# Layer 2 linear attention: the output projection as three products of rounded parts, later in the PE order

## Chip, core and metric

The kernel runs on one core of a Trainium2 chip. The metric is the device time of one execution in microseconds. PE is TensorE (matrix products), PEld its weight loads, DVE VectorE, ACT ScalarE, POOL GpSimd, and SP the engine that issues most transfers.

## What is computed

The program is four layers, each a normalisation, an attention and a feed-forward part. The change touches the attention of layer 2 alone. Cut to it:

```python
q, k, v = to_heads(x @ Wq), to_heads(x @ Wk), to_heads(x @ Wv)     # 16 heads, 64 / 64 / 128 wide
s = clip(to_heads(x @ Ws), -32, 32)
o = _chunk_abc(q, k, v, s)            # two gated running sums with a softmax between them
g = x @ Wg                            # 16 heads, 128 wide
o = o * rsqrt(mean(o * o, axis=-1) + EPS) * g_norm_weight
o = o * (g * sigmoid(g))
return o.reshape(b, t, VALUE_DIM) @ Wo     # the output projection, 2048 -> 256
```

All inputs and the output are float32. x is 4 batches of 512 tokens and 256 channels.

## The kernel before

`layer2_abc` works in 32 units. A unit is one batch and one pair of heads. Eight units share one of two weight slots in turn (four batches each), so eight units make a round and there are four rounds; rounds 1 and 2 run as a loop on every engine. The units are numbered 0 to 31 here, and `k` is the number within a round.

A product in rounded parts is `split_matmul`: a float32 operand is held as a rounded part (`hi`) and the rest (`lo`), and three products are added, hi times hi, hi times lo and lo times hi (the stationary operand named first). The projections q, k, s, v and g are made so, the output projection is not: it multiplies the float32 `oT` by the float32 `w_o`.

Each engine has its own written order of work, and semaphores tie them. On PE a unit `u` runs: `scores`, `chunk_sums`, the projections s, q, k of the next unit, `ok`, v0 of the next unit, `turn_out(u-1)` (it transposes the gated output of the unit before into the PSUM tile `pde`), v1, `emit(u-1)` (the output projection, into the PSUM tile `pab`), g0, `turn_w`, g1, `weights`, three transposes, `ov`. Each of v0, v1, g0 and g1 is twelve products 256 columns wide. `emit` makes eight products, for four token tiles and two heads. `weights` writes `pab` too, so it waits until DVE has added the projection to x (`y_added`).

On ACT, `emit` (L1134) copies `pde` to `oT`, scaled by `g_norm_weight`. On DVE a unit has one long stretch: masks (L1201), sums (L1210, L1224), the gated output (L1239), a scan (L1187) and a reciprocal (L1189) for the next unit, then the logits of this unit (L1263 to L1265), their sum (L1270), the weights `wt` (L1274), which `turn_w` transposes, and the addition to x (L1245).

The weights of a slot arrive by SP (`AbcWeights.load`). For the slot that is free ACT writes the rounded part (L1104) at the end of unit k = 1 and of unit k = 5 (not in the last round), and POOL the rest (`rest_of_weights`, L879) right after, in the unit that follows; that happens seven times. The first slot is split in the stage before (`split`, L761 and L755), where DVE (L771) also makes the rest of x. `w_o` is loaded apart and is not split.

Of the kernel before, what the change touches and what calls it, by code (L numbers as in the profile page):

```python
# [20 lines left out]
F32 = mybir.dt.float32  # L21
ALU = mybir.AluOpType
ACT = mybir.ActivationFunctionType
AX = mybir.AxisListType

P = 128
B, T, D = 4, 512, 256
# [92 lines left out]
def in_chunks(w):  # L120

    if len(w.shape) == 1:
        return w.rearrange("(c p) -> p c", p=P)
    return w.rearrange("(c p) n -> p c n", p=P)
# [590 lines left out]
class AbcWeights:  # L715


    def __init__(self, st, dram):
        self.dram, self.PV = dram, 2 * P
        self.WQ, self.WC = 3 * DC * P, 3 * DC * P + 2 * DC * self.PV  # L720
        self.raw, self.parts = st.sb("w_raw", [P, 2, self.WC]), st.sb_parts("w", [P, 2, self.WC])
        self.o = st.sb("w_o", [P, 2, 2, D])
        self.arrived, self.hi_ready, self.split = [st.sem("w0_in"), st.sem("w1_in")], st.sem("w_hi"), st.sem("w_split")

    def qks(self, t, slot):
# [1 line left out]

    def vg(self, t, slot):
        return t[:, slot, self.WQ:self.WC].rearrange("p (k c n) -> p k c n", k=2, c=DC)

    def load(self, sp, slot, hp):
        for k, n in enumerate(("Ws", "Wq", "Wk")):
            sp.dma_start(self.qks(self.raw, slot)[:, k, :, :],
                         in_chunks(self.dram["L2_attn_" + n])[:, :, bass.ds(hp * P, P)]
                         ).then_inc(self.arrived[slot], 16)
        for k, n in enumerate(("Wv", "Wg")):
            sp.dma_start(self.vg(self.raw, slot)[:, k, :, :],
                         in_chunks(self.dram["L2_attn_" + n])[:, :, bass.ds(hp * self.PV, self.PV)]
                         ).then_inc(self.arrived[slot], 16)
        sp.dma_start(self.o[:, slot, :, :], in_chunks(self.dram["L2_attn_Wo"])[:, bass.ds(hp * 2, 2), :]  # L740
                     ).then_inc(self.arrived[slot], 16)

    def load_first(self, sp):
# [30 lines left out]
def layer2_abc(nc, st, core, dram, a, w):  # L774
# [17 lines left out]
    HP, DK, DV, NCH = 8, 64, 128, TB  # L792
# [1 line left out]
    PER = 2 * B  # L794
    ROUNDS = HP // 2
    ones = st.sb("ones", [P, T])
    w_raw, w_in_parts, w_o, w_qks, w_vg, load = w.raw, w.parts, w.o, w.qks, w.vg, w.load
    gnorm = st.sb("gnorm", [P, 1])
    qT, kT, eT = (st.sb(n, [P, 2, T]) for n in ("qT", "kT", "eT"))
    rT = st.sb("rT", [P, T])  # L800
# [8 lines left out]
    on, gr = (st.sb(n, [P, 2, NCH, DV]) for n in ("on", "gr"))  # L809
    sq = on  # L810
    ms, rstd = st.sb("ms", [P, 8]), st.sb("rstd", [P, 8])
    oT = st.sb("oT", [P, 2, T])

    ring = [st.ps(f"ring{k}", [P, T]) for k in range(3)]
    pab = st.ps("pab", [P, 2, T])
# [1 line left out]
    pde = st.ps("pde", [P, 2, T])  # L817
# [1 line left out]
             "c_ready r_ready v_copied tanh_ready gate_ready k_turned e_turned r_turned k_tok_ready e_tok_ready "  # L819
             "r_tok_ready scores_ready sm_ready hk_sums hk_step ok_ready hv_sums hv_step zeros logit_step ex_ready "  # L820
             "er_ready den_step wt_ready w_turned wT_ready am_sums am_ready ov_ready sq_ready ms_step rstd_ready "
             "gr_ready on_ready o_turned oT_ready y_ready y_added").split()
    s = {n: sem(n) for n in names}
    w_in, w_hi, w_split = w.arrived, w.hi_ready, w.split

# [34 lines left out]
    with nc.Block() as block:  # L860
# [42 lines left out]
        def _(pe):  # L903
# [94 lines left out]
            def emit(u, k):  # L998
                slot = (k // B) % 2
                pe.wait_ge(s["oT_ready"], u + 1)  # L1000
                for t in range(NCH):
                    for h in range(2):
                        cols = oT[:, h, :].rearrange("d (g q p) -> d g p q", q=P, p=2)[:, t // 2, t % 2, :]
                        ins = pe.matmul(pyy[:, t, :], cols, w_o[:, slot, h, :], start=(h == 0), stop=(h == 1))  # L1004
                ins.then_inc(s["y_ready"], 1)

            def ok(u, k):
# [59 lines left out]
            def unit(u, k, first, last):  # L1067
                kn = (k + 1) % PER

                def project(steps):  # L1070
                    if not last:
                        part(steps, u + 1, kn)

                scores(u, k)
                chunk_sums(u, k)
                project("s q k")
                ok(u, k)
                project("v0")
                if not first:
                    turn_out(u - 1)  # L1080
                project("v1")
                if not first:

                    emit(u - 1, (k - 1) % PER)
                project("g0")
                turn_w(u)
                project("g1")
                weights(u, k)
                project("kt et rt")
                ov(u, k)  # L1090
# [6 lines left out]
        @block.scalar  # L1097
        def _(act):
            act.preload_act_table(ACT.Exp)
            act.wait_ge(s["once_in"], 16)  # L1100

            def split_weights(slot, loads):
                act.wait_ge(w_in[slot], loads)
                act.activation(w_in_parts.hi[:, slot, :], w_raw[:, slot, :], ACT.Copy).then_inc(w_hi, B)  # L1104

            def copy(ready, n, out, in_, done, **kw):
                act.wait_ge(s[ready], n)
                act.activation(out, in_, ACT.Copy, **kw).then_inc(s[done], 1)

            def project_q(u, k):  # L1110
                copy("q_ready", u + 1, qT[:, k % 2], bank("q")[:], "q_copied", scale=DK ** -0.5)

            def project_e(u, k):
                act.wait_ge(s["s_clipped"], u + 1)
                act.activation(eT[:, k % 2], eT[:, k % 2], ACT.Exp).then_inc(s["e_ready"], 1)

            def project_v(u, k, half):
                copy("v_ready", 2 * u + half + 1, v[:, k % 2, 2 * half:2 * half + 2],
                     bank(f"v{half}")[:].rearrange("t (c v) -> t c v", v=PV), "v_copied")

            def project_g(u, k, half):

                act.wait_ge(s["g_ready"], 2 * u + half + 1)
                act.activation(th[:, 2 * half:2 * half + 2], bank(f"g{half}")[:].rearrange("t (c v) -> t c v", v=PV),
                               ACT.Tanh, scale=0.5).then_inc(s["tanh_ready"], 1)

            def project_turned(u, k, names):
                for x, dst, n in (("kt", k_tok, "k"), ("et", e_tok, "e"), ("rt", r_tok, "r")):
                    if x in names:
                        copy(n + "_turned", u + 1, dst[:, k % 2], chunks(bank(x)[:]), n + "_tok_ready")  # L1130

            def emit(u):
                act.wait_ge(s["o_turned"], u + 1)
                act.activation(oT[:], pde[:], ACT.Copy, scale=gnorm[:, 0:1]).then_inc(s["oT_ready"], 1)  # L1134

            def unit(u, k, first, last):
                n, kn = u + 1, (k + 1) % PER
                if not last:
                    project_e(n, kn)
                    project_q(n, kn)  # L1140
                    project_v(n, kn, 0)
                if not first:
                    emit(u - 1)
                if not last:
                    project_v(n, kn, 1)
                act.wait_ge(s["logit_step"], 3 * (u + 1))
                act.activation(ex[:], lg[:], ACT.Exp).then_inc(s["ex_ready"], 1)  # L1147
                if not last:
                    project_g(n, kn, 0)
                copy("w_turned", u + 1, wT[:], pc[:], "wT_ready")  # L1150
                if not last:
                    project_g(n, kn, 1)
                    project_turned(n, kn, ("kt", "et", "rt"))
                act.wait_ge(s["ov_ready"], u + 1)
                act.activation(sq[:], pov, ACT.Square).then_inc(s["sq_ready"], 1)  # L1155
                if split_in(u, k) and not (k == 5 and last_round(u)):

                    split_weights(*split_in(u, k))

            project_e(0, 0)  # L1160
            project_q(0, 0)
            project_v(0, 0, 0)
            project_v(0, 0, 1)
            project_g(0, 0, 0)
            project_g(0, 0, 1)
            project_turned(0, 0, ("kt", "et", "rt"))
            rounds(act, unit)
            emit(HP * B - 1)

        @block.vector  # L1170
        def _(dve):
# [65 lines left out]
            def gated(u):  # L1237
                dve.wait_ge(s["gr_ready"], u + 1)
                dve.tensor_tensor(on[:], pov, gr[:], ALU.mult).then_inc(s["on_ready"], 1)  # L1239

            def emit(u, k):
                dve.wait_ge(s["y_ready"], u + 1)
                b = k % B
                x = core.x[:, 4 * b:4 * b + 4, :]
                dve.tensor_tensor(x, pyy, x, ALU.add).then_inc(s["y_added"], 1)  # L1245

            def unit(u, k, first, last):
# [8 lines left out]
                if not last:  # L1256
# [8 lines left out]
                do(dve.tensor_tensor(heads8(lg[:]), heads8(lg[:]), mx[:].unsqueeze(2).to_broadcast([P, 8, DK]),  # L1265
                                     ALU.subtract))
                do.close()
                dve.wait_ge(s["ex_ready"], u + 1)
                do = Steps(dve, s["den_step"], 2 * u, 2)
                do(dve.reduce_sum(den[:], heads8(ex[:]), AX.X))  # L1270
# [17 lines left out]
            project_g(0, 0, 1)  # L1288
            rounds(dve, unit)
            gated(HP * B - 1)  # L1290
            emit(HP * B - 1, PER - 1)


# [1838 lines left out]
```

## Time and profile before

| | |
|---|---|
| runs | 2517.26, 2521.18, 2522.17 us, median 2521.18 us |
| the profiled execution | 2518.28 us, its span 2516.6 us |
| layer 2 attention within it, first product to last addition | 729 to 1594 us |
| PE busy over the span | 2002.5 us (80%) |
| DVE, ACT, POOL busy | 1359.4 us (54%), 736.1 us (29%), 643.2 us (26%) |
| mean granted TensorE clock | 0.873 of full speed |

The span runs from the first to the last instruction; the 1.7 us beside it lie around it. Busy shares are averages over stages that have different limits. In the forty slices of the page PE stands at 9 tenths or more in nearly all slices between 760 and 1550 us, with the granted clock at 9 tenths or more, and DVE at 7 to 8 tenths. Float32 products appear in the trace as two records each: L1004 has 512 records for 32 times 8 products.

### The profile page before, as it was taken

Reading aid. Unit: us, or ns where it says so; the run is one execution under the profiler, and the core shown is the slowest. Engines: PE = TensorE matmul, PEld = TensorE weight load, DVE = VectorE, ACT = ScalarE, POOL = GpSimd, SP = SyncE. Lnnn points to the kernel's source line nnn. Section 1 sums busy time; section 2 is a strip of 40 time slices with the busy share of each in tenths; the row PEclk is TensorE's granted clock in tenths of the full one; section 3 lists DMA queues with packets and bytes.
Section 4 is the critical chain, followed back from the end, with each engine's and each line's share of the span. In section 5 each row is a group of like instructions: output and inputs, shape, how many; then the busy total and the mean of one; then the engine's idle time right before and its main releaser. Section 6 shows DMA issues by size and latency. Waiting matters only on the chain. (4 is left out here: it accounts for less than half of the span.)

```text
span 2516.6 us, 36742 instructions
## 1 busy us (share of the span) xinstructions
PE 2002.5 (80%) x13156; PEld 1575.2 (63%) x13156; DVE 1359.4 (54%) x2712; ACT 736.1 (29%) x1400; POOL 643.2 (26%) x707
## 2 busy tenths in 40 slices
PE   3951297998049999999999999699977974999991
PEld 2530286665048889888898888345556863656660
DVE  3254533444357776776767776466643774322222
ACT  2131032443033333333333332215533222322220
POOL 0001174444712221222212221352232100600004
PEclk8775557998579999999999999799997995999995
DMA  6406223442310000000000000000001005111113
GB/s 208 171 4 195 88 82 105 134 133 91 104 47 1 20 1 20 1 20 21 1 20 1 20 1 1 28 1 2 2 1 45 7 27 191 67 32 45 44 42 107
DMA packets 108462, 134.11 MB, mean 53 GB/s; under 512 B 14668, under 2 KB 84104, under 8 KB 107784
## 3 DMA queue, kind: packets, MB, share of 16 engines
q1 hardware_dynamic: 99080, 106.69, 13.3%
q0 software_dynamic: 9216, 25.18, 3.1%
q8 instruction: 108, 1.77, 0.3%
q14 instruction: 58, 0.48, 0.1%
HBM read 81.49 MB, written 50.33 MB: 52 GB/s over the span
## 5 line engine op out<-in xcount | busy, mean ns | idle before, releaser
L105 PE MATMUL a_ring<-a_w_hi,l_xnT_hi 128*128 128x256 f32 x512 | 157.9, 308 | 0.0
L263 PE MATMUL n_turned<-consts,xn 128*128 128x128 f32 x128 | 24.8, 380 | 160.6 <-DVE xn L245 160.6
L105 PE MATMUL a_ring<-a_w_hi,l_xnT_lo 128*128 128x256 f32 x512 | 144.8, 283 | 0.0
L105 PE MATMUL a_ring<-a_w_lo,l_xnT_hi 128*128 128x256 f32 x512 | 144.6, 282 | 0.0
L889 POOL TENSOR_TENSOR a_rstd<-a_ms,consts 128x8 f32<-128x8 f32 x32 | 52.4, 1637 | 351.1 <-DVE a_ms L1234 351.1
L2195 POOL DMA_INDIRECT l_slots_in<-xn,f_row_of x96 | 107.8, 1123 | 66.9 <-DVE f_row_of L2352 38.0
L263 PEld LDWEIGHTS n_turned<-consts,xn 128*128 128x128 f32 x128 | 23.1, 204 | 162.5 <-DVE xn L245 161.7
L1004 PE MATMUL a_pab<-a_w_o,a_oT 128*128 128x256 f32 x512 | 120.4, 389 | 2.4 <-ACT a_oT L1134 2.4
L886 POOL TENSOR_TENSOR a_wt<-a_ex,a_r_tok 128x512 f32<-128x512 f32 x32 | 40.9, 1277 | 316.1 <-ACT a_ex L1147 316.1
L2429 PE MATMUL f_pgu<-f_gate_up_w,f_xT 128*128 x384 | 107.4, 403 | 3.4 <-ACT f_xT L2484 2.0
L2540 DVE TENSOR_TENSOR f_gu<-f_pgu,f_bias 128x256 f32<-128x256 f32 x96 | 40.8, 425 | 127.2 <-PE f_pgu L2429 107.3
L1189 DVE RECIPROCAL a_rT<-a_rT 128x512 f32<-128x512 f32 x32 | 107.3, 3353 | 1.1
L1004 PEld LDWEIGHTS a_pab<-a_w_o,a_oT 128*128 128x128 f32 x512 | 99.8, 200 | 12.8 <-ACT a_oT L1134 3.0
L105 PE MATMUL a_ring<-l_xnT_hi,a_w_hi 128*128 128x512 f32 x192 | 83.4, 435 | 25.9 <-DVE a_hv L1210 13.4
L1447 PE MATMUL b_ring<-b_keys,b_qm 32*128 32x128 f32 (+2 forms) x896 | 91.1, 339 | 14.8 <-DVE b_nm L1648 9.4
L2625 POOL DMA_INDIRECT f_back<-l_slots_out,f_row_of x32 | 30.4, 949 | 280.2 <-DMA l_slots_out<-f_yb 270.8
L1233 DVE TENSOR_REDUCE a_ms<-a_on 128x8 f32<-128x1024 f32 x32 | 39.1, 1221 | 112.7 <-ACT a_on L1155 112.7
L1604 ACT ACTIVATE b_work<-b_ring 128x1024 f32<-128x1024 f32 (+1 forms) x96 | 81.1, 881 | 62.1 <-PE b_ring L1454 61.2
L105 PEld LDWEIGHTS a_ring<-a_w_lo,l_xnT_hi 128*128 128x128 f32 x512 | 98.0, 191 | 0.8
L2736 DVE COPY f_hT<-f_ph 128x512 f32<-128x512 f32 x40 | 27.7, 692 | 130.9 <-PE f_ph L2666 130.9
L105 PEld LDWEIGHTS a_ring<-a_w_hi,l_xnT_hi 128*128 128x128 f32 x512 | 97.7, 191 | 0.6
L105 PEld LDWEIGHTS a_ring<-a_w_hi,l_xnT_lo 128*128 128x128 f32 x512 | 97.7, 191 | 0.0
(434 smaller groups left out, 5565.3 us busy)
## 6 DMA issues: line engine op xcount, KB each, us to landing
f_xb<-l_slots_in SPq DMA_DIRECT2D x136, 128.0 KB, 2.1
l_slots_out<-f_yb SPq DMA_DIRECT2D x136, 128.0 KB, 1.7
l_slots_in<-l_zeros SPq DMA_DIRECT2D x4, 3072.0 KB, 23.5
l_slots_in<-l_zeros SPq DMA_DIRECT2D x4, 1280.0 KB, 14.7
f_down_w<-L_ffn_w_down_dram SPq DMA_DIRECT2D x1, 4096.0 KB, 22.9
f_gate_w<-L_ffn_w_dram SPq DMA_DIRECT2D x2, 2048.0 KB, 10.4
f_up_w<-L_ffn_w_dram SPq DMA_DIRECT2D x2, 2048.0 KB, 18.6
f_down_w<-L_ffn_wo_dram SPq DMA_DIRECT2D x4, 1024.0 KB, 14.7
```

What stands on the lines that cost most here:

```text
L105: ins = pe.matmul(out, a, b, start=start and k == 0, stop=stop and k == 2, **kw)
L263: ins = pe.transpose(turned[:, t % SLOTS, c * P:(c + 1) * P], row_of(t)[:, c * P:(c + 1) * P], core.ident)
L886: pool.tensor_tensor(wt[:], ex[:], r_tok[:, k % 2], ALU.mult).then_inc(s["er_ready"], 1)
L889: pool.tensor_tensor(rstd[:], ms[:], core.consts[:, C_HALF:C_HALF + 8], ALU.pow).then_inc(s["rstd_ready"], 1)
L1004: ins = pe.matmul(pyy[:, t, :], cols, w_o[:, slot, h, :], start=(h == 0), stop=(h == 1))
L1189: dve.reciprocal(rT[:], rT[:]).then_inc(s["r_ready"], 1)
L1233: do(dve.reduce_sum(ms[:], sq[:].rearrange("t h c v -> t (h c) v"), AX.X))
L1447: return pe.matmul(ps[:, i, at:at + k1 - k0], qm[strip(j), p, c, b * T + q * P:b * T + (q + 1) * P], keys[strip(j), p, c, b * T + k0:b * T ...
L1604: act.activation(probs[:, g % 2, 2 * pair:2 * pair + 2, T_AT[k]:T_AT[k] + w], slot["t", g, pair, k][:, :, 0:w], ACT.Exp).then_inc(s["exp_r ...
L2195: pool.indirect_dma_start(self.xs[:, :], bass.IndirectOffsetOnAxis(ap=self.row_of[:, k, t:t + 1], axis=0), core.xn[:, t, :], None).then_in ...
L2429: ins = pe.matmul(pgu[:, b % 2, 0:2 * I], xT[:, b % 2, c, :], r.gate_up[:, bass.ds(e, 1), c, :, :], start=(c == 0), stop=(c == DC - 1))
L2540: dve.tensor_tensor(gu[:, b % RH].rearrange("p k i -> p (k i)"), pgu[:, b % 2, 0:2 * I], r.bias[:, bass.ds(e, 1), :, :].rearrange("p e k i ...
```

## The change

`Wo` is loaded behind the other weights of its slot in one tile, so that the rounded part and the rest of it are made with theirs: each split on ACT and POOL is 2304 columns wide instead of 1792. ACT writes the rounded part of `oT`, and a new step on DVE, `rest_of_o`, writes the rest. It stands after the third logit step and ahead of the sum of the exponentials. `emit` on PE makes 24 products of parts instead of 8 of float32, and stands behind g0 instead of ahead of it.

```diff
@@ AbcWeights
-        self.raw, self.parts = st.sb("w_raw", [P, 2, self.WC]), st.sb_parts("w", [P, 2, self.WC])
-        self.o = st.sb("w_o", [P, 2, 2, D])
+        self.WA = self.WC + 2 * D
+        self.raw, self.parts = st.sb("w_raw", [P, 2, self.WA]), st.sb_parts("w", [P, 2, self.WA])
+    def out(self, t, slot):
+        return t[:, slot, self.WC:self.WA].rearrange("p (h n) -> p h n", h=2)
-        sp.dma_start(self.o[:, slot, :, :], in_chunks(self.dram["L2_attn_Wo"])[:, bass.ds(hp * 2, 2), :]
+        sp.dma_start(self.out(self.raw, slot), in_chunks(self.dram["L2_attn_Wo"])[:, bass.ds(hp * 2, 2), :]
@@ layer2_abc
-    oT = st.sb("oT", [P, 2, T])
+    oT = st.sb_parts("oT", [P, 2, T])
@@ PE, emit
-                        cols = oT[:, h, :].rearrange("d (g q p) -> d g p q", q=P, p=2)[:, t // 2, t % 2, :]
-                        ins = pe.matmul(pyy[:, t, :], cols, w_o[:, slot, h, :], start=(h == 0), stop=(h == 1))
+                        cols = oT.view(lambda x: x[:, h, :].rearrange("d (g q p) -> d g p q", q=P, p=2)
+                                       [:, t // 2, t % 2, :])
+                        ins = split_matmul(pe, pyy[:, t, :], cols, w_in_parts.view(lambda x: w.out(x, slot)[:, h, :]),
+                                           start=(h == 0), stop=(h == 1))
@@ PE, unit
                 project("v1")
+                project("g0")
                 if not first:
                     emit(u - 1, (k - 1) % PER)
-                project("g0")
                 turn_w(u)
@@ ACT, emit
-                act.activation(oT[:], pde[:], ACT.Copy, scale=gnorm[:, 0:1]).then_inc(s["oT_ready"], 1)
+                act.activation(oT.hi[:], pde[:], ACT.Copy, scale=gnorm[:, 0:1]).then_inc(s["oT_hi_ready"], 1)
@@ DVE
+            def rest_of_o(u):
+                dve.wait_ge(s["oT_hi_ready"], u + 1)
+                dve.scalar_tensor_tensor(out=oT.lo[:], in0=pde[:], scalar=gnorm[:, 0:1], in1=oT.hi[:].bitcast(F32),
+                                         op0=ALU.mult, op1=ALU.subtract).then_inc(s["oT_ready"], 1)
@@ DVE, unit, behind the third logit step
+                if not first:
+                    rest_of_o(u - 1)
                 dve.wait_ge(s["ex_ready"], u + 1)
@@ DVE, after the last unit
             gated(HP * B - 1)
+            rest_of_o(HP * B - 1)
             emit(HP * B - 1, PER - 1)
```

On PE, in a unit, the end of v1 (`ring1`), the projection (`pab`) and the start of g0 (`ring2`) stand so before:

```order
L105 MATMUL a2_ring1<-a2_w_lo,l2_xnT_hi 128x256
L105 MATMUL a2_ring1<-a2_w_hi,l2_xnT_lo 128x256
L1004 MATMUL a2_pab<-a2_w_o,a2_oT 128x256 x8
L105 MATMUL a2_ring2<-a2_w_hi,l2_xnT_hi 128x256
L105 MATMUL a2_ring2<-a2_w_lo,l2_xnT_hi 128x256
```

And now the end of g0 and the first of the 24 products:

```order
L105 MATMUL a2_ring2<-a2_w_lo,l2_xnT_hi 128x256
L105 MATMUL a2_ring2<-a2_w_hi,l2_xnT_lo 128x256
L105 MATMUL a2_pab<-a2_w_hi,a2_oT_hi 128x256
L105 MATMUL a2_pab<-a2_w_lo,a2_oT_hi 128x256
L105 MATMUL a2_pab<-a2_w_hi,a2_oT_lo 128x256
```

The projection has moved behind g0, directly ahead of `turn_w`. On DVE, in a unit inside the loop, from the scan (shown with the operation's short name) to the addition to x, before:

```order
L1187 SCALAR_TENSOR_TENSOR a_rT<-a_ones,a_eT 128x512
L1189 RECIPROCAL a_rT<-a_rT 128x512
L1263 TENSOR_TENSOR a_lg<-a_pc,a_r_tok 128x512
L1264 TENSOR_REDUCE a_mx<-a_lg 128x8
L1265 TENSOR_TENSOR a_lg<-a_lg,a_mx 128x512
L1270 TENSOR_REDUCE a_den<-a_ex 128x8
L1271 RECIPROCAL a_den<-a_den 128x8
L1274 TENSOR_TENSOR a_wt<-a_wt,a_den 128x512
L1245 TENSOR_TENSOR x<-a_pab,x 128x1024
```

And now, with the line numbers of the changed kernel:

```order
L1192 SCALAR_TENSOR_TENSOR a_rT<-a_ones,a_eT 128x512
L1194 RECIPROCAL a_rT<-a_rT 128x512
L1273 TENSOR_TENSOR a_lg<-a_pc,a_r_tok 128x512
L1274 TENSOR_REDUCE a_mx<-a_lg 128x8
L1275 TENSOR_TENSOR a_lg<-a_lg,a_mx 128x512
L1248 SCALAR_TENSOR_TENSOR a_oT_lo<-a_pde,a_gnorm,a_oT_hi 128x1024
L1282 TENSOR_REDUCE a_den<-a_ex 128x8
L1283 RECIPROCAL a_den<-a_den 128x8
L1286 TENSOR_TENSOR a_wt<-a_wt,a_den 128x512
L1255 TENSOR_TENSOR x<-a_pab,x 128x1024
```

The new step is the one row more; nothing else on DVE has moved against the rest.

## Rows read from the trace of the kernel before

**Rows 1.** Page, costliest groups: count | busy us, mean ns | idle before, releaser.
```profile
L1004 PE MATMUL a_pab<-a_w_o,a_oT 128*128 128x256 f32 x512 | 120.4, 389 | 2.4 <-ACT a_oT L1134 2.4
```

**Rows 2.** Windows, one unit: us, busy of each engine (instructions), PEclk, DMA, GB/s.
```profile
1398.90:1424.70 25.80, 25.42 (x208) 23.16 (x208) 18.93 (x30) 8.64 (x14) 4.82 (x3) 1.00 0.00 1
```

**Rows 3.** Timeline, ACT copy of three units: start, us, engine, line, operation, [idle <-releaser].
```profile
1410.24 1.12 ACT L1134 ACTIVATE a_oT<-a_pde,a_gnorm 128x1024 f32<-128x1024 f32 x1 [0.28 <-PE a_pde L995]
...
1436.00 1.12 ACT L1134 ACTIVATE a_oT<-a_pde,a_gnorm 128x1024 f32<-128x1024 f32 x1 [0.28 <-PE a_pde L995]
...
1462.65 1.12 ACT L1134 ACTIVATE a_oT<-a_pde,a_gnorm 128x1024 f32<-128x1024 f32 x1 [0.28 <-PE a_pde L995]
```

**Rows 4.** Timeline, PE of an ordinary unit: projection, g0, transposed weights.
```profile
1411.41 3.34 PEld L1004 LDWEIGHTS a_pab<-a_w_o,a_oT 128*128 128x128 f32 x16
...
1411.47 3.67 PE L1004 MATMUL a_pab<-a_w_o,a_oT 128*128 128x256 f32 x16
...
1414.77 0.19 PEld L105 LDWEIGHTS a_ring<-a_w_hi,l_xnT_hi 128*128 128x128 f32 x1
...
1416.31 0.46 PEld L1024 LDWEIGHTS a_pc<-consts,a_wt 128*128 128x128 f32 x4
```

**Rows 5.** Timeline, DVE of the same unit: the third logit step, the weights.
```profile
1412.16 0.69 DVE L1265 TENSOR_TENSOR a_lg<-a_lg,a_mx 128x512 f32<-128x512 f32 x1
...
1414.97 0.69 DVE L1274 TENSOR_TENSOR a_wt<-a_wt,a_den 128x512 f32<-128x512 f32 x1 [0.43 <-POOL a_wt L886]
```

**Rows 6.** Timeline, products of parts back to back: first and last of 48.
```profile
736.03 0.28 PE L105 MATMUL a_ring<-a_w_hi,l_xnT_hi 128*128 128x256 f32 x1
...
741.66 0.28 PE L105 MATMUL a_ring<-a_w_hi,l_xnT_lo 128*128 128x256 f32 x1
```

**Rows 7.** Groups by line: a DVE step with one PSUM and one SBUF input.
```profile
L1245 DVE TENSOR_TENSOR x<-a_pab,x 128x1024 f32<-128x1024 f32 x32 | 39.0, 1217 | 11.0 <-PE a_pab L1004 11.0
```

**Rows 8.** Timeline: an ordinary scan, then a unit in which POOL splits weights.
```profile
1406.26 1.21 DVE L1187 TENSOR_TENSOR_SCAN a_rT<-a_ones,a_eT 128x512 f32<-128x512 f32 x1
...
1429.63 4.02 POOL L879 TENSOR_TENSOR a_w_lo<-a_w_raw,a_w_hi 128x1792 fp32r<-128x1792 f32 x1
...
1432.05 2.68 DVE L1187 TENSOR_TENSOR_SCAN a_rT<-a_ones,a_eT 128x512 f32<-128x512 f32 x1
...
1437.17 3.34 PEld L1004 LDWEIGHTS a_pab<-a_w_o,a_oT 128*128 128x128 f32 x16
...
1439.42 0.69 DVE L1265 TENSOR_TENSOR a_lg<-a_lg,a_mx 128x512 f32<-128x512 f32 x1
...
1442.99 0.42 PEld L1024 LDWEIGHTS a_pc<-consts,a_wt 128*128 128x128 f32 x4 [0.86 <-DVE a_wt L1274]
```

**Rows 9.** Timeline and windows: PE after two idle stretches, and its clock.
```profile
761.40 0.66 PE L1024 MATMUL a_pc<-consts,a_wt 128*128 128x128 f32 x4 [3.54 <-DVE a_wt L1274]
...
762.31 0.41 PE L105 MATMUL a_ring<-a_w_hi,l_xnT_hi 128*128 128x256 f32 x1
...
764.02 0.41 PE L105 MATMUL a_ring<-a_w_hi,l_xnT_lo 128*128 128x256 f32 x1
...
762.00:767.00 5.00, 5.00 (x44) 4.66 (x43) 1.56 (x3) 1.19 (x2) 0.00 (x0) 0.66 0.00 0
...
1168.37 0.50 PE L105 MATMUL a_ring<-l_xnT_hi,a_w_hi 128*128 128x512 f32 x1 [1.77 <-DVE a_hv L1210]
...
1166.00:1170.00 4.00, 2.23 (x10) 1.54 (x9) 3.52 (x10) 0.63 (x1) 0.66 (x1) 1.00 0.01 2
```

**Rows 10.** Timeline, the stage ahead of the first unit: both splits.
```profile
717.67 1.70 ACT L761 ACTIVATE a_w_hi<-a_w_raw 128x1792 fp32r<-128x1792 f32 x1 [0.34 <-PEq L198]
...
719.52 3.98 POOL L755 TENSOR_TENSOR a_w_lo<-a_w_raw,a_w_hi 128x1792 fp32r<-128x1792 f32 x1 [7.11 <-ACT a_w_hi L761]
720.35 7.64 DVE L771 TENSOR_TENSOR l_xnT_lo<-l_xnT,l_xnT_hi 128x1024 fp32r<-128x1024 f32 x4 [4.43 <-ACT l_xnT_hi L764]
```

**Rows 11.** Timeline, PE: the last output projection.
```profile
1585.84 6.55 PE L1004 MATMUL a_pab<-a_w_o,a_oT 128*128 128x256 f32 x16 [1.20 <-ACT a_oT L1134]
```

More of the change, by code:

```diff
@@ L796, in layer2_abc @@
     ones = st.sb("ones", [P, T])
-    w_raw, w_in_parts, w_o, w_qks, w_vg, load = w.raw, w.parts, w.o, w.qks, w.vg, w.load
+    w_raw, w_in_parts, w_qks, w_vg, load = w.raw, w.parts, w.qks, w.vg, w.load
     gnorm = st.sb("gnorm", [P, 1])
@@ L821, in layer2_abc @@
              "er_ready den_step wt_ready w_turned wT_ready am_sums am_ready ov_ready sq_ready ms_step rstd_ready "
-             "gr_ready on_ready o_turned oT_ready y_ready y_added").split()
+             "gr_ready on_ready o_turned oT_hi_ready oT_ready y_ready y_added").split()
     s = {n: sem(n) for n in names}
```

## Prediction

> **What bounds the kernel now.** I read the forty slices first: between 760 and 1550 us PE is busy nearly throughout, so the layer 2 attention is the stage to look at. Then one unit of it by windows [rows 2]: PE is busy 25.42 of 25.80 us at the full clock (1.00, which is 2.4 GHz), DVE 18.93, ACT and POOL far less. A unit lasts 25.77 us, from one copy of ACT to the next, or 26.65 us where POOL splits weights [rows 3]. So PE's work sets the unit, and there is hardly idle time in which more of it, or a wait, could vanish. The timeline shows what PE does around the projection [rows 4]: its loads begin at 1411.41, g0 at 1414.77, `turn_w` at 1416.31. The projection takes 3.36 us of PE, and g0 1.54 us. PE waits for its input almost never now, 2.4 us in all 32 units [rows 1].
>
> DVE is the engine to watch. It runs a serial stretch from the mean square, which waits for the end of `ov`, up to the third logit step, which ends at 1412.16 + 0.69 = 1412.85 [rows 5]. That is later than the point at which PE starts the projection today. It does no harm, because nothing in the projection depends on it.
>
> **The change, part by part.**
>
> *PE's products.* Eight float32 products (16 records) become 24 of parts. Forty-eight products of parts of the same shape, 256 columns, stand back to back in the trace, from 736.03 to 741.66: 5.63 / 47 = 0.12 us each [rows 6]. So 24 take 2.88 us, and 2.95 with the slower start that a group has after a wait or a float32 product (g0 takes 1.54 for twelve [rows 4], not 1.44). PE saves 3.36 - 2.95 = 0.41 us there, and g0, now right behind v1, 0.10: 0.51 us in a unit. If this were all, 31 units inside the stage would give back 16 us. What the unit needs is that the input is there.
>
> The trace puts a float32 product at 3.36 / 8 = 0.42 us and one of parts at 0.12, a ratio of 3.5. The Trainium skill (FP8 and Floating Point Precision, TensorE Precision Notes) says that true FP32 takes four passes through the array, so three products would be three quarters of 3.36, an estimate of 2.52 us instead of 2.95. By that the sum below would be 0.43 x 31 = 13 us lower; the measured pace decides, and the sum goes by it.
>
> *The new wait, ordinary unit.* `emit` now waits for `rest_of_o`, which DVE starts behind the third logit step, at 1412.85 + 0.03. ACT's rounded part is long there (1410.24 + 1.12 = 1411.36 [rows 3]). The nearest row for its length is the addition to x, also 128x1024 with one PSUM and one SBUF input: 1.22 us [rows 7]. So it ends at 1414.10, and PE can start at about 1414.16. PE has finished g0 at 1411.41 + 1.44 = 1412.85. It stands idle 1.31 us. Behind the waiting `emit` are `turn_w`, g1, `weights` and `ov`, hence the whole rest of the unit. `turn_w` comes at 1414.16 + 2.95 = 1417.11 instead of 1416.31 [rows 4]: **+0.80 us**. The start of DVE's stretch hangs on `ov`, which moves with PE, so this repeats in every unit and doesn't add up to more or less.
>
> *What hides the rest.* DVE's sum of the exponentials comes 0.5 us later, and the weights end at about 1415.8 instead of 1415.66 [rows 5]: covered, since `turn_w` starts at 1417.1. The addition to x now follows the projection at 1417.3 and ends at 1418.5; PE wants `pab` again behind g1, at about 1419.1, so 0.5 us of cover is left. ACT's copy keeps its length; only its name changes. The load of `Wo` is the same transfer into another tile.
>
> *A unit in which POOL splits weights.* These are seven of the 31, and here DVE's stretch is longer. A scan takes 1.21 us, but 2.68 us when it starts at 1432.05 while POOL's split runs from 1429.63 to 1433.65 [rows 8]: 1.08 us after the split's end, so it made next to no progress before. The split grows from 1792 to 2304 columns, 4.02 x 2304 / 1792 = 5.17 us. If the scan again waits for it, everything behind it on DVE comes 1.15 us later still. The third logit step then ends at 1439.42 + 0.69 + 1.15 = 1441.26, `rest_of_o` at 1442.51, PE starts at 1442.57 and reaches `turn_w` at 1445.52 instead of 1442.99 [rows 8]: **+2.53 us**. If the scan doesn't wait longer, it is 1.38.
>
> *The clock there.* In such a unit PE has ended g0 at 1437.17 + 1.44 = 1438.61 and stands idle 3.96 us. The nearest rows are the first unit, where PE was idle 3.54 us ahead of 761.40 and then ran at the lower level for a while (eight products from 762.31 to 764.02, 0.21 us apart; mean clock 0.66 over 762 to 767), and two idles of 1.77 us around 1165 us that left the clock at 1.00 [rows 9]. An idle of 3.96 us is nearest to the first, so I take the fall: 5 us x (1 - 0.66) = **1.7 us** a unit. Its bounds are 0 and 24 x 0.09 = 2.2 us. The 1.31 us of an ordinary unit is nearest to the 1.77, so I take no fall there.
>
> *Ahead of the first unit and behind the last.* ACT's first split grows by 1.70 x 512 / 1792 = 0.49 us, POOL's by 1.14 us. DVE's four steps take 7.64 us there and begin while POOL splits [rows 10]; I let them end later by both, **+1.6 us** (bounds 0.5 and 1.6). In unit 31, without projections, the projection follows ACT's copy at once; with DVE's step between I take **+0.7**. After the last unit the wait costs 1.27 us, but 24 products at the lower clock, 0.21 each, take 5.1 us against 6.55 [rows 11]: **-0.1**.
>
> *Sum.* Ordinary units 23 x 0.80 = 18.4; units with a split 7 x 2.53 = 17.7, and their clock 7 x 1.7 = 11.9; ends 1.6 + 0.7 - 0.1 = 2.2. Together 50.2 us on the profiled execution of 2518.28, which is 2568.5. The median of the runs lies 2.9 us above that execution, so between 2568.5 and 2571.4: I say **2570 us**.
>
> **The rivals.**
>
> *The short stall.* The scan doesn't wait longer for the wider split, and the clock stays at its full level. Then 18.4 + 7 x 1.38 + 2.2 = 30 us: about **2549**. For it speaks that a stall of 2.8 us lies between the rows of 1.77 and 3.54; against it, that the scan's excess matches the rest of POOL's operation to 0.1 us. With only the clock staying up it is 2558, inside the forecast's own range.
>
> *Not slower: the rest is early enough.* If `rest_of_o` ended before PE is through with g0, PE's saving would show: 23 x 0.51 = 12 us back. In the units with a split the weights would still come 1.15 us late: +8, and +2 at the ends. That is **2517**, or 2509 where the scan doesn't wait longer. It decides at one point: DVE's third logit step must end 0.80 us earlier against PE than it does in [rows 5] for break-even, 1.3 for the whole. Nothing in the change shortens DVE's stretch ahead of it, so I give it little.
>
> *The clock falls in ordinary units too.* 1.31 us of idle in each, beside the small waits that are there, might let it drop. At 1.7 us each: 23 x 1.7 = 39 more, **2609**. Against it stands the clock of 1.00 after the idles of 1.77 us [rows 9].
>
> **How the numbers follow.** Forecast 0.70, with a range of its own from 2557 (no fall of the clock) to 2577 (steps on DVE and the first products a tenth longer). Short stall 0.14. Not slower 0.08, half of it within the measurable. Clock falls everywhere 0.08. To hold the time 8 times in 10 the range takes in the short stall and part of the way to the higher clock loss: 2546 to 2588. About 0.2%, 5 us, is what a measurement of this kernel can tell from no change. Faster by more: 0.04; within: 0.04; slower: 0.92.
>
> **What the profile will show.** Right: 768 records of the projection's products instead of 512, 0.12 us apart; PE idle ahead of the first of them in every unit, released by DVE's `rest_of_o`, about 1.3 us in an ordinary unit and about 4 in seven of them; units of 26.6 and about 31 us; POOL's split 5.2 us long and the scan in it 3.8; a granted clock under 1.00 behind the long idles. Wrong: if PE goes from g0 into the projection without idle time, the second rival holds; if the idle is there and the scan stays at 2.68 us, the first; if the ordinary units show 0.21 us between products, the third. If the products stand wider apart than 0.12 us at full clock, the term of PE's work is mis-sized.

## The result and the profile after

The changed kernel takes 2572.03 us, the median of four runs (2569.68 to 2572.16), against 2520.46 us for the kernel before in the same comparison. The ratio is 1.0204, with a 95% interval from 1.0186 to 1.0222, so it is 47 to 56 us slower. The forecast was 2570. The profiled execution took 2569.68 us with a span of 2568.0 and a mean granted clock of 0.867 (before: span 2516.6, 0.873).

The groups of instructions of the kernel after, by line: count | busy us, mean ns of one | idle time before them and what ended it.

```profile
L105 PE MATMUL a_pab<-a_w_hi,a_oT_hi 128*128 128x256 f32 x256 | 84.2, 329 | 59.6 <-DVE a_oT_lo L1248 59.6
...
L1192 DVE TENSOR_TENSOR_SCAN a_rT<-a_ones,a_eT 128x512 f32<-128x512 f32 x32 | 56.5, 1767 | 0.0
...
L1248 DVE SCALAR_TENSOR_TENSOR a_oT_lo<-a_pde,a_gnorm,a_oT_hi 128x1024 fp32r<-128x1024 f32 x32 | 41.1, 1284 | 5.1 <-ACT a_oT_hi L1139 4.0
...
L882 POOL TENSOR_TENSOR a_w_lo<-a_w_raw,a_w_hi 128x2304 fp32r<-128x2304 f32 x7 | 35.9, 5124 | 0.0
```

The first row answers to [rows 1]: PE stood idle 2.4 us ahead of the projection in the whole kernel before, and now it stands idle 59.6 us, all of it released by DVE's new step at L1248. The other two parts of the products have as many records, so there are 768.

An ordinary unit of the kernel after, timeline: start, us, engine, line, operation, [idle <-releaser]. It answers to [rows 4, 5].

```profile
1446.71 1.12 ACT L1139 ACTIVATE a_oT_hi<-a_pde,a_gnorm 128x1024 fp32r<-128x1024 f32 x1 [0.28 <-PE a_pde L998]
...
1448.65 0.69 DVE L1275 TENSOR_TENSOR a_lg<-a_lg,a_mx 128x512 f32<-128x512 f32 x1
...
1449.26 0.28 PE L105 MATMUL a_ring<-a_w_hi,l_xnT_lo 128*128 128x256 f32 x1
...
1449.37 1.28 DVE L1248 SCALAR_TENSOR_TENSOR a_oT_lo<-a_pde,a_gnorm,a_oT_hi 128x1024 fp32r<-128x1024 f32 x1
...
1450.71 0.39 PE L105 MATMUL a_pab<-a_w_hi,a_oT_hi 128*128 128x256 f32 x1 [1.18 <-DVE a_oT_lo L1248]
...
1453.59 0.29 PE L105 MATMUL a_pab<-a_w_hi,a_oT_lo 128*128 128x256 f32 x1
...
1453.71 0.60 PE L1029 MATMUL a_pc<-consts,a_wt 128*128 128x128 f32 x4
...
1453.91 1.22 DVE L1255 TENSOR_TENSOR x<-a_pab,x 128x1024 f32<-128x1024 f32 x1 [1.69 <-PE a_pab L105]
```

ACT's rounded part is done at 1447.83. The last product of g0 stands at 1449.26, and PE's next one at 1450.71, behind DVE's step (1449.37 + 1.28 = 1450.65). DVE gets to that step only after the third logit step. So the products wait for DVE's queue, not for ACT. From the first of them to `turn_w` it is 1453.71 - 1450.71 = 3.00 us, 0.125 us from product to product.

A unit in which POOL splits weights, timeline of the kernel after. It answers to [rows 8].

```profile
1466.93 5.13 POOL L882 TENSOR_TENSOR a_w_lo<-a_w_raw,a_w_hi 128x2304 fp32r<-128x2304 f32 x1
...
1469.34 3.80 DVE L1192 TENSOR_TENSOR_SCAN a_rT<-a_ones,a_eT 128x512 f32<-128x512 f32 x1
...
1473.32 1.12 ACT L1139 ACTIVATE a_oT_hi<-a_pde,a_gnorm 128x1024 fp32r<-128x1024 f32 x1 [0.28 <-PE a_pde L998]
...
1475.87 0.28 PE L105 MATMUL a_ring<-a_w_hi,l_xnT_lo 128*128 128x256 f32 x1
...
1478.55 1.28 DVE L1248 SCALAR_TENSOR_TENSOR a_oT_lo<-a_pde,a_gnorm,a_oT_hi 128x1024 fp32r<-128x1024 f32 x1
...
1479.89 0.58 PE L105 MATMUL a_pab<-a_w_hi,a_oT_hi 128*128 128x256 f32 x1 [3.74 <-DVE a_oT_lo L1248]
...
1482.19 0.41 PE L105 MATMUL a_pab<-a_w_lo,a_oT_hi 128*128 128x256 f32 x1
...
1482.40 0.41 PE L105 MATMUL a_pab<-a_w_hi,a_oT_lo 128*128 128x256 f32 x1
...
1482.83 0.29 PE L105 MATMUL a_pab<-a_w_lo,a_oT_hi 128*128 128x256 f32 x1
...
1503.78 1.12 ACT L1139 ACTIVATE a_oT_hi<-a_pde,a_gnorm 128x1024 fp32r<-128x1024 f32 x1 [0.28 <-PE a_pde L998]
```

The scan that began inside the split takes 3.80 us and ends 1.08 us after it (1473.14 against 1472.06), and everything on DVE behind it is late. PE is idle 3.74 us, and its products then stand 0.21 us apart, which is 1.2 GHz, until about 1482.8. From copy to copy of ACT, the unit ahead of 1473.32 lasts 26.61 us and the one behind it 30.46.

To compare the stages I take the table load of ACT that opens the normalisation ahead of the attention, and the one that opens the next. Timeline of the kernel after:

```profile
695.71 1.28 ACT L269 ACT_TABLE_LOAD   x1 [92.93 <-PEq L116]
...
1642.56 1.28 ACT L269 ACT_TABLE_LOAD   x1 [7.62 <-PEq L863]
```

The same two loads of the kernel before:

```profile
702.74 1.28 ACT L269 ACT_TABLE_LOAD   x1 [93.07 <-PEq L116]
...
1593.93 1.28 ACT L269 ACT_TABLE_LOAD   x1 [8.15 <-PEq L860]
```

The stage grew from 891.19 to 946.85 us, by 55.66. What lies ahead of it was 7.03 us shorter in this execution, and what lies behind it 2.78 us longer: 55.66 - 7.03 + 2.78 = 51.4, the difference of the spans. The change touches nothing ahead of the stage. Over the eight experiments below its start lay between 695.6 and 703.5 us, whichever kernel it was.

### The profile page after: what moved, and what is told of

Read it like the earlier page. It is cut to its first block and busy times, and to the rows that moved or that the text cites. A ratio compares the mean times of both kernels' runs of the same rounds, so it can differ in the third digit from the quotient of the medians.

```text
span 2568.0 us, 37286 instructions
## 1 busy us (share of the span) xinstructions
PE 2000.2 (78%) x13412; PEld 1578.6 (61%) x13412; DVE 1406.8 (55%) x2744; ACT 738.2 (29%) x1400; POOL 651.5 (25%) x707
## 3 DMA queue, kind: packets, MB, share of 16 engines
q1 hardware_dynamic: 99080, 106.69, 13.1%
## 5 line engine op out<-in xcount | busy, mean ns | idle before, releaser
L105 PE MATMUL a_ring<-a_w_hi,l_xnT_hi 128*128 128x256 f32 x512 | 152.6, 298 | 0.0
L105 PE MATMUL a_pab<-a_w_hi,a_oT_hi 128*128 128x256 f32 x256 | 84.2, 329 | 59.6 <-DVE a_oT_lo L1248 59.6
L105 PE MATMUL a_ring<-l_xnT_hi,a_w_hi 128*128 128x512 f32 x192 | 83.2, 433 | 26.6 <-POOL a_hk L877 13.9
L105 PEld LDWEIGHTS a_pab<-a_w_hi,a_oT_hi 128*128 128x128 f32 x256 | 58.0, 226 | 66.5 <-DVE a_oT_lo L1248 66.5
```

What stands on the lines that cost most here:

```text
L105: ins = pe.matmul(out, a, b, start=start and k == 0, stop=stop and k == 2, **kw)
```

## The experiments

**Theory.** PE's products get cheaper by half a microsecond in a unit, as computed. The loss is the wait for DVE's rest: DVE reaches it too late in every unit, later still where POOL's wider split holds back the scan, and there the long idle also lowers the clock. **Rivals.** The 24 products themselves, or the place behind g0, cost the time; or the widening of the weights alone does, or the wait alone does without the split and the clock.

**The wait taken away (no_lo_wait).** Edit of the kernel after:

```
-                pe.wait_ge(s["oT_ready"], u + 1)
+                pe.wait_ge(s["oT_hi_ready"], u + 1)
...
+                        cols = Split(cols.hi, cols.hi)
```

> The changed kernel, but the projection waits for the rounded part of oT only and reads that in place of the rest; the third product of each three is therefore not the right one (it uses the rounded part twice). DVE still makes the rest, at its place. Theory (the 1.2 us stall behind DVE's step is the loss, the products themselves gain): ordinary units 25.3 us, 0.5 under the 25.77 of the kernel before; units with a split about 27.8, since the weights come 1.15 us late; 2515 to 2530 us in all, against 2572 of the changed kernel. Rival (the 24 products, their loads or the longer instruction stream cost it): units stay at 26.4 or more, over 2545 us.

Measured: 2522.71 us, ratio 1.0019 [1.0009, 1.0029]. The stage takes 896.26 us. The timeline of this kernel has PE's wait in a unit with a split, and ACT's copies at both ends of an ordinary unit:

```profile
1442.41 0.45 PEld L1030 LDWEIGHTS a_pc<-consts,a_wt 128*128 128x128 f32 x4 [2.62 <-DVE a_wt L1287]
...
1463.58 1.12 ACT L1140 ACTIVATE a_oT_hi<-a_pde,a_gnorm 128x1024 fp32r<-128x1024 f32 x1 [0.28 <-PE a_pde L998]
...
1488.81 1.12 ACT L1140 ACTIVATE a_oT_hi<-a_pde,a_gnorm 128x1024 fp32r<-128x1024 f32 x1 [0.28 <-PE a_pde L998]
```

PE here multiplies by the rounded part a second time where the rest belongs, so that the number of products stays. The copies are 25.23 us apart, 0.54 below the 25.77 of [rows 3] (0.51 in the mean of all ordinary units): that is what the cheaper products are worth, and neither they nor their place costs anything. Of the 51.6 us, some 47 go with the wait (0.0204 - 0.0019 = 0.0185 of the time before). The time doesn't fall below that of before because the split units still take 27.8 us, as expected, in two cases and 29.2 to 29.4 in five: PE's loads now wait 2.62 us for the weights, which come late behind the scan as well, and in those five the clock fell behind that wait.

**The wide split alone (wide_split).** Edit of the kernel before: `Wo` is loaded into a wider `w_raw`, POOL and ACT split 2304 columns, and the projection stays in float32.

```
+        self.WA = self.WC + 2 * D
+        self.raw, self.parts = st.sb("w_raw", [P, 2, self.WA]), st.sb_parts("w", [P, 2, self.WA])
...
+                        ins = pe.matmul(pyy[:, t, :], cols, w.out(w_raw, slot)[:, h, :], start=(h == 0), stop=(h == 1))
```

> The kernel before with one part of the change alone: Wo lies behind the other weights of its slot and is split with them (2304 columns instead of 1792), but the projection stays float32 and reads the unsplit Wo. Theory (the scan on DVE makes no progress until POOL's operation has ended): scans of 3.8 us in seven units, these units 27.8 us instead of 26.65, ordinary ones unchanged at 25.77; 7 x 1.15 + 1.3 ahead of the first unit = 9 us slower, 2530. Rival (the scan is only slowed a little, its end does not follow POOL's): scans stay at 2.7, 2520 to 2523.

Measured: 2527.1 us, ratio 1.0036 [1.0023, 1.0048]. Ordinary units stay at 25.77 us; the seven with a split take 27.71 to 27.75 instead of 26.64 to 26.69. Timeline of one of them:

```profile
1431.04 5.11 POOL L882 TENSOR_TENSOR a_w_lo<-a_w_raw,a_w_hi 128x2304 fp32r<-128x2304 f32 x1
...
1433.45 3.79 DVE L1190 TENSOR_TENSOR_SCAN a_rT<-a_ones,a_eT 128x512 f32<-128x512 f32 x1
...
1445.47 0.42 PEld L1027 LDWEIGHTS a_pc<-consts,a_wt 128*128 128x128 f32 x4 [1.93 <-DVE a_wt L1277]
```

The scan lasts 3.79 us without any other part of the change, and the wait for the weights grows from 0.86 [rows 8] to 1.93 us. So the widening costs 1.07 us in each of seven units (7.50 in all) and nothing in the other units.

**The old place (old_place).** Edit of the kernel after: `emit` goes back ahead of g0.

```
-                project("g0")
                 if not first:
 
                     emit(u - 1, (k - 1) % PER)
+                project("g0")
```

> The changed kernel with the move on PE undone: the 24 products stand ahead of g0 again. Theory (PE waits until DVE's rest is there, wherever the projection stands, and the move lets g0 fill 1.44 us of that): the stall is 2.7 us in an ordinary unit and about 5.3 in one with a split; ordinary units 28.1 to 28.3 us at full clock, 2625 us in all; if the clock falls after 2.7 us of idle too, up to 1.7 us more in each ordinary unit, 2665. Rival (the place makes no difference since something else sets the unit): 26.7 us, 2572.

Measured: 2636.9 us, ratio 1.0481 [1.0463, 1.05]. Timeline of two neighbouring ordinary units:

```profile
1444.86 0.40 PE L105 MATMUL a_pab<-a_w_hi,a_oT_hi 128*128 128x256 f32 x1 [2.69 <-DVE a_oT_lo L1248]
...
1474.56 0.40 PE L105 MATMUL a_pab<-a_w_hi,a_oT_hi 128*128 128x256 f32 x1 [2.61 <-DVE a_oT_lo L1248]
```

Windows of the same kernel (length, busy time of PE, its loads, DVE, ACT and POOL, granted clock, DMA share, GB/s):

```profile
1390.00:1450.00 60.00, 51.36 (x415) 47.13 (x415) 42.01 (x60) 18.14 (x26) 14.72 (x7) 0.91 0.00 1
```

Without g0 in front the idle is 1.4 to 1.5 us longer in each ordinary unit. About half of these then take 28.0 us and half 29.6, and the granted clock over these 60 us is 0.91. The move behind g0 is thus the good part of the change: without it the change costs another 0.0277 of the time before, by the two ratios, which is 70 us.

**The idle filled (fill).** Edit of the kernel after: in units with a split PE computes 28 products ahead of the projection that nothing uses.

```
+                    if k in (2, 6) and not (k == 6 and last_round(u)):
+                        for n in range(28):
+                            pe.matmul(pyy[:, 0, :], a.hi[:, n % 2, 0:P],
+                                      w_vg(w_in_parts.hi, (k // B) % 2)[:, 0, n % 2, :], start=True, stop=True)
```

> The changed kernel with 28 idle-time products put in front of the projection in the seven units in which POOL splits weights; they write the projection's own PSUM tile, which the projection then starts afresh, and take 3.4 us of the 3.8 that PE waits there. Theory (the long idle lets the clock fall to 1.2 GHz, and that costs 1 to 1.7 us a unit on top of the wait): products of the projection stay 0.12 us apart, clock 1.00, units with a split 29.2 us instead of 30.5 to 31.9; 8 to 13 us faster than the changed kernel, about 2561. Rival (the clock costs nothing that the wait for DVE would not cost anyway): 2570 or more.

Measured: 2556.7 us, ratio 1.0170 [1.0147, 1.0192]. Timeline of such a unit:

```profile
1465.20 3.52 PE L1091 MATMUL a_pab<-a_w_hi,l_xnT_hi 128*128 128x256 f32 x28
...
1469.12 0.39 PE L105 MATMUL a_pab<-a_w_hi,a_oT_hi 128*128 128x256 f32 x1 [0.40 <-DVE a_oT_lo L1251]
```

The projection still starts when DVE is done, but PE comes to it at full clock (1.00 from 1465.2 to 1472): these units take 29.12 to 29.22 us (mean 29.17) instead of 30.46 to 31.86 (mean 30.99), 1.82 us less each, and the stage is 13.7 us shorter; by the ratios it is 0.0034 of the time, 9 us, with some 5 us of uncertainty on each ratio. More work on PE, less time: this is the clock's share. The rest, 29.17 - 26.66 = 2.51 us a unit, is the wait.

**POOL's split in four pieces, after and before (after_pieces, before_pieces).** The same edit of both kernels (576 columns a piece after, 448 before):

```
-                pool.tensor_tensor(w_in_parts.lo[:, slot, :], w_raw[:, slot, :],
-                                   w_in_parts.hi[:, slot, :].bitcast(F32), ALU.subtract).then_inc(w_split, B)
+                for piece in range(4):
+                    at = slice(piece * 576, (piece + 1) * 576)
+                    ins = pool.tensor_tensor(w_in_parts.lo[:, slot, at], w_raw[:, slot, at],
+                                             w_in_parts.hi[:, slot, at].bitcast(F32), ALU.subtract)
+                ins.then_inc(w_split, B)
```

> The changed kernel with POOL's split of the weights issued as four operations of 576 columns (about 1.3 us each) instead of one of 2304; nothing else. Theory (the scan waits for one whole operation of POOL, not for the work as such): the scan ends at most 1.3 us late instead of 2.6, the stall in units with a split is 1.2 to 2.5 us, the clock stays up in most of them, these units take 26.7 to 28 us instead of 30.5 to 31.9; 20 to 30 us faster than the changed kernel, 2540 to 2552. Rival (POOL's next piece takes hold before DVE gets in, so that the scan waits for all four): 2570 and more.

> The kernel before with POOL's split of 1792 columns issued as four of 448 (about 1.0 us each). Theory: the scan in these seven units takes at most 2.2 us instead of 2.7, PE waits less than the 0.86 us for the transposed weights; units with a split at 25.8 to 26.3 us instead of 26.65, 3 to 6 us faster than the kernel before. Rival (four operations wait for one another as one does): no change.

Measured: 2542.99 us, ratio 1.0110 [1.0095, 1.0125], for the kernel after; 2512.97 us, 0.9992 [0.9984, 1.0001], for the kernel before. Timeline of a split unit of after_pieces:

```profile
1449.29 6.48 POOL L884 TENSOR_TENSOR a_w_lo<-a_w_raw,a_w_hi 128x576 fp32r<-128x576 f32 x4
...
1451.70 1.46 DVE L1195 TENSOR_TENSOR_SCAN a_rT<-a_ones,a_eT 128x512 f32<-128x512 f32 x1
```

The scan takes 1.46 us instead of 3.80, the split units 26.81 to 26.89, close to the ordinary 26.6 to 26.9, and the stage 917.36. POOL takes 6.48 us for what took 5.13, and nobody waits for it. So about half of the loss (0.0094 of 0.0204 by the ratios, 29.5 of 55.7 us in the stage) hung on the length of one POOL operation, by way of the scan. In the kernel before the scans take about 2 us and its units 25.97 instead of 26.65; that is 4.8 us in seven units and 3.2 in the stage (888.00 us), and in the time it can't be told from nothing.

**DVE's rest earlier (early_lo).** Edit of the kernel after:

```
                 do(dve.tensor_tensor(lg[:], chunks(pc[:]), r_tok[:, k % 2], ALU.mult))
+                if not first:
+                    rest_of_o(u - 1)
...
                 do.close()
-                if not first:
-                    rest_of_o(u - 1)
```

> The changed kernel with DVE's new step (the rest of oT) two steps earlier, right behind the first logit step; PE's order stays. Theory: the rest is there when PE has ended g0, so the stall ahead of the projection is gone, but the logits, and with them the weights that turn_w transposes, come 1.3 us later: PE waits there instead, about 1.1 us. Ordinary units 26.3 us (0.55 over the kernel before, against 0.9 now), about 8 us faster than the changed kernel, 2560 to 2567. Rival (the wait for the rest was the only one, and its place decides alone): 25.3 us, 2535.

Measured: 2555.08 us, ratio 1.0157 [1.0137, 1.0176]; ordinary units 26.4 us. Waits of this kernel from 776 to 1500 us (engine, line, what was waited for: us in total, times, longest):

```profile
PE a_pc L1029 <- DVE a_wt L1286: 22.8, 23, 1.0
...
PE a_pab L105 <- DVE a_oT_lo L1248: 16.1, 7, 2.3
```

Waits of the kernel after from 776 to 1580 us, with the one for the addition to x:

```profile
DVE x L1255 <- PE a_pab L105: 61.4, 29, 4.0
PE a_pab L105 <- DVE a_oT_lo L1248: 53.3, 29, 3.8
```

Of the 27 units in this window the wait for the rest remains in only 7, those with a split, but in 23 PE now waits for the weights, about 1 us each. In an ordinary unit DVE's 1.28 us mostly changed places within its serial stretch: what came out in front was paid behind, and 0.2 us are left as a gain. The time is below the 2560 to 2567 us expected because the split units gained too, which the expectation left out: they take 29.12 us in the mean instead of 30.99, and that is 13.1 of the 17.0 us by which the stage is shorter.

**Reordered, with pieces (reorder_pieces).** The early rest and the pieces as above. In addition PE takes g1 and the products of kt and et between the projection and what needs the weights, and DVE and ACT take the g0 part ahead of the wait for the exponentials and for the logits.

```
-                turn_w(u)
                 project("g1")
+                turn_w(u)
+                project("kt et")
                 weights(u, k)
-                project("kt et rt")
+                project("rt")
```

> All of it: DVE's new step behind the first logit step, POOL's split in four pieces, and PE, ACT and DVE reordered so that other work stands where the weights are late: g1 ahead of turn_w, two of the three transposes ahead of the score products with the weights, the first gate on DVE ahead of the sum of the exponentials. Theory (the products of parts save PE 0.5 us a unit, which shows once no wait stands against it): ordinary units 25.2 to 25.4 us, units with a split 25.3 to 26.8, 8 to 15 us faster than the kernel before, about 2505. Rival (another wait takes its place, at the addition to x or at the masks): ordinary units 25.8 or more, no faster than the kernel before.

Measured: 2501.17 us, ratio 0.9942 [0.9928, 0.9956]: faster than both kernels. The stage takes 875.37 us. Timeline:

```profile
1443.56 1.12 ACT L1143 ACTIVATE a_oT_hi<-a_pde,a_gnorm 128x1024 fp32r<-128x1024 f32 x1 [0.28 <-PE a_pde L1001]
...
1468.77 1.12 ACT L1143 ACTIVATE a_oT_hi<-a_pde,a_gnorm 128x1024 fp32r<-128x1024 f32 x1 [0.28 <-PE a_pde L1001]
```

Waits from 776 to 1500 us:

```profile
PEld a_pab L1043 <- ACT a_wT L1117: 4.7, 28, 0.2
...
PE a_pab L105 <- DVE a_oT_lo L1252: 2.7, 2, 1.3
```

A unit takes 25.21 us, what no_lo_wait has without the wait, and now with the whole computation. The 53.3 us of waiting for the rest are 2.7, in two units (their scans took 2.48 us, the others 1.38 to 1.47).

The kernel before with the same reordering was not run, so one might ask whether the order alone gained the 0.56 us. Windows of one ordinary unit answer that, first of the kernel before, then of this one (columns as for old_place):

```profile
1410.24:1436.01 25.77, 25.39 (x208) 23.16 (x207) 18.89 (x30) 10.05 (x15) 8.80 (x4) 1.00 0.01 2
1443.56:1468.77 25.21, 24.81 (x216) 22.86 (x215) 20.20 (x31) 8.46 (x13) 4.85 (x3) 1.00 0.01 1
```

PE's idle time in the unit is nearly the same, 0.38 and 0.40 us; its busy time fell by 0.58, and no_lo_wait, without the reordering, has 24.85 us too. So in the ordinary units the gain is that of the products. In the split units, where the pieces alone gave 4.8 of the 5.9 us over the kernel before, it is mostly that of the pieces. This shows that the changed arithmetic is worth having, and that it was the order around it that lost the time.

## Why the prediction was right, and where it was not

**PE's products: right.** 24 products were put at 2.95 us and take 3.00; the saving was put at 0.51 us a unit, and the units shown of no_lo_wait and reorder_pieces have 0.54 and 0.56.

**The wait in an ordinary unit: right.** +0.80 us was forecast. From ACT's first copy to its thirtieth there are 29 units from copy to copy. They sum to 806.78 us against 757.43, which is 49.35 more; 30.32 of that belong to the seven split units, so each of the 22 ordinary ones has 19.03 / 22 = +0.87. (The forecast counted 23; the last of them runs into unit 31 and is counted with the end of the stage below.) The terms for DVE's step and for the products were a little small: 1.28 us, where the addition in [rows 7] gave 1.22, and 3.00 for 2.95.

**The split units: right in sum and in both parts.** Forecast were 2.53 us for the wait and 1.7 for the clock, 29.6 in seven units. Measured were 30.3; fill parts them into 2.51 and 1.82. The 1.82 is a mean: against fill the clock cost 1.3 to 1.5 us in four of the units and 2.2 to 2.7 in the three in which all 24 products ran at the lower clock, so the forecast's bound of 2.2 was passed there. The scan was forecast at 3.8 us, and wide_split gives the unit's growth from it alone as 1.07 where the sum had 1.15.

**The end of the stage: wrong.** For unit 31 and the last projection the sum had +0.7 - 0.1, and +0.80 for the ordinary unit ahead of them: +1.4. From ACT's copy at 1583.55 to the end of the stage it is 59.01 us, against 53.95 from the copy at 1539.98 before: +5.06. The step that failed is the term of +0.7 for unit 31, which took only DVE's step into account. Timeline of that unit's projection in the kernel before:

```profile
1565.92 3.73 PE L1004 MATMUL a_pab<-a_w_o,a_oT 128*128 128x256 f32 x16 [1.20 <-ACT a_oT L1134]
1569.48 0.60 PE L1024 MATMUL a_pc<-consts,a_wt 128*128 128x128 f32 x4
```

And in the kernel after:

```profile
1613.19 0.58 PE L105 MATMUL a_pab<-a_w_hi,a_oT_hi 128*128 128x256 f32 x1 [2.60 <-DVE a_oT_lo L1248]
...
1618.26 0.41 PE L105 MATMUL a_pab<-a_w_hi,a_oT_lo 128*128 128x256 f32 x1
...
1618.48 1.03 PE L1029 MATMUL a_pc<-consts,a_wt 128*128 128x128 f32 x4
```

Windows of an ordinary unit and of this stretch (columns as for old_place):

```profile
1446.00:1472.00 26.00, 24.44 (x211) 22.31 (x209) 19.53 (x30) 10.30 (x14) 9.86 (x4) 1.00 0.01 2
1610.00:1620.00 10.00, 6.91 (x31) 6.12 (x29) 5.02 (x7) 2.08 (x3) 1.27 (x1) 0.53 0.01 2
```

PE waits 2.60 us instead of 1.20, which is +1.40. Twenty-four products at the lower clock take 5.29 us there (1618.48 - 1613.19), where the float32 ones took 3.56 (1569.48 - 1565.92) at the full clock: +1.73. The forecast reckoned with that price behind the last unit, but not here. Another +1.49 lies ahead of this projection: behind an idle time of 3.61 us, which both kernels have, PE's products up to ACT's next copy take 6.67 us instead of 5.18, because the lower clock set in sooner (0.50 from 1604 to 1613, against 0.73 from 1559.6 to 1565.9 before). What is left is the wait of unit 30, +0.81, as in any ordinary unit, +0.15 behind unit 31's projection, and -0.52 behind the last unit.

Of this the wait belongs to the change: it is 2.60 us in all six kernels in which DVE's step stands ahead of this projection, and 1.20 in the four others (before, before_pieces, wide_split, no_lo_wait). The clock's share comes and goes without the new products. In wide_split the float32 projection takes 5.65 us in this place, and in before_pieces the stretch behind the 3.61 us takes 6.47, though PE's order of work is that of the kernel before in both. How much of the clock's share the change brought stays open.

**Ahead of the first unit:** from the opening load to ACT's first copy it is 81.06 us instead of 79.81, +1.25 where +1.6 was forecast, and within its bounds. DVE's four steps take 8.71 us there instead of 7.64. The seven other kernels with the wide split have 79.8 to 82.2 us for the same stretch, so the single number says little.

**The total** came out nearer than its parts, 2570 forecast and 2572.03 measured. The stage was forecast 50.2 us longer and was 55.7 longer in this trace: of the 5.5 us between, 3.7 lie at its end, 1.4 in the ordinary units and 0.7 in those with a split, and ahead of the first unit 0.35 go the other way. The rest of the span was 4.2 us shorter, 7.0 ahead of the stage against 2.8 longer behind it, and the start of the stage moves by as much without the change. That these two nearly cancel is luck. The median of the runs lies 2.4 us above the profiled execution, as the forecast had taken it from before.

**The rivals.** The short stall fell: the scan did wait longer. That the rest is early enough was false as the kernel stands, yet its condition is what reorder_pieces builds, and then PE's saving shows. That the clock falls in ordinary units is false here (1.00 in the window of the ordinary unit), but true in old_place, whose idle is 1.4 to 1.5 us longer.

## What to carry to other kernels

When a product is taken in rounded parts, the second part of an operand is made behind the first, here by another engine: look up where that engine stands in its own serial work at that moment, and give the array other work up to there, before counting the cheaper products. Moving the late step forward on its engine mostly hands the wait to the next step, unless that step's consumer moves as well. A long operation on a side engine can be the cause of a stall two engines away; cutting it in pieces is a small edit that shows it.

## What the runs showed of the hardware

**A scan inside a POOL operation makes next to no progress until POOL is done.** Seven scans in each of the ten traces begin inside a POOL operation that makes the weights' rest, and all 70 end 1.08 us behind the end of the operation in which they began; a scan alone takes 1.21 to 1.23 us. 5.1 us of split give a scan of 3.5 to 3.8 us (the kernel before: 4.02 and 2.68 [rows 8]). With the split in four pieces it is the end of one piece that counts. The scan then takes 1.4 to 1.5 us where it began late in a piece of 1.4 us, about 2.0 in before_pieces, and 2.48 where it began just behind the start of one (two units of reorder_pieces).

The Trainium skill (SBUF — State Buffer, section "SBUF: two separate sides") describes this as an exclusive lock on the ports that the two engines share: of a GpSimd operation that reads SBUF and a VectorE operation with two SBUF inputs, as the split and the scan are here, the one that starts first holds it for its whole instruction, and the other is blocked. The runs agree, down to the pieces: between two of POOL's instructions the scan got in. In after_pieces POOL's next piece is then longer, 2.35 us instead of 1.41, and the four take 6.48 us where the one took 5.13.

**The same idle does not always lower the clock.** Behind 3.74 us it fell in all seven units. Behind 2.4 us without a product it fell in five of seven split units of no_lo_wait (29.3 us) and not in the other two (27.8), behind 2.3 us in four of the seven of early_lo, and behind 2.6 to 2.9 us in about half of the ordinary units of old_place (granted clock of the 3 us behind the idle time 0.54 to 0.76 where it fell, 1.00 where it did not). Behind 1.2 us, and behind the 1.77 of [rows 9], it did not fall.

**A step of the same size has its own price by its form.** DVE's step with a product by a per-partition factor and a subtraction takes 1.284 us, the addition with the same operands' sizes and places 1.224, both means of 32. The first also writes a rounded result; which of the differences costs the 0.06 us is not shown.
